# The opening and the last expert of an attention and mixture-of-experts kernel: where the first four heads are stacked, who makes the mask terms, and in what order the last down product runs

## What was changed

All four heads of the first group are now stacked by TensorE and ScalarE from selectors in four tiles that GpSimd fills (before: two heads, two tiles), and the reload of the first group from DRAM is gone. The integer mask of the first batch entry is turned into the mask term by two ScalarE passes a block, and VectorE does the subtraction for all four blocks, two before step 0 and two in steps 2 and 3 (before: GpSimd made two blocks and VectorE two, both passes). The projection of the second half of q moves from step -8 to step 1, those of k and v by one or two steps. TensorE gets 8 matmuls of filler at step -8, and a first q projection that waits for the transposed x one chunk at a time. In the last expert, the down product of the expert before is packed into the first four of eight iterations, its outputs are weighted and scattered from iteration 4 on, and the last down product is done one half of the tokens after the other, each half in its own bank.

```diff
--- before.py
+++ after.py
@@ -44,16 +44,17 @@
 BY_VECTOR = (1, 3, 6, 8, 12, 14)
 
 
-WARM = {"start": 15, "norm": 12, "softmax": 0}
-
-
-BY_TENSOR = 2
+WARM = {"start": 15, "scores": 8, "norm": 12, "softmax": 0}
+
+
+BY_TENSOR = 4
 
 
 START = [(-15, "k", 0, "dve", 3), (-13, "xT", 0, "act", 4), (-13, "xT", 1, "act", 5), (-11, "q", 0, "dve", 6),
-         (-10, "sk", 0, "act", 3), (-9, "sk", 1, "act", 4), (-8, "q", 1, "dve", 0), (-7, "sq", 0, "act", 5),
-         (-6, "sq", 1, "act", 6)]
-START_LATER = [(2, "k", 1, "dve"), (5, "v", 0, "dve"), (8, "v", 1, "dve"), (11, "v", 2, "dve"), (14, "v", 3, "dve")]
+         (-10, "sk", 0, "act", 3), (-9, "sk", 1, "act", 4), (-7, "sq", 0, "act", 5), (-6, "sq", 1, "act", 6),
+         (2, "sk", 2, "act", 6), (3, "sq", 2, "act", 6), (4, "sk", 3, "act", 6), (5, "sq", 3, "act", 6)]
+START_LATER = [(1, "q", 1, "dve"), (4, "k", 1, "dve"), (7, "v", 0, "dve"), (9, "v", 1, "dve"), (12, "v", 2, "dve"), (15, "v", 3, "dve")]
+FIRST_MASKS = [-11, -9, -4, -3]
 PROJECTIONS = [6, 8, 12, 15, 39, 42, 55, 57, 60, 63]
 FIRST_PROJECTIONS = [17, 19, 22, 26]
 DIVISION = 4
@@ -188,6 +189,7 @@
         stats = sb("stats", [P, QT, 6], F32, proj, "right")
         mv = sb("mv", [P, QT, 2], F32, proj, "right")
         rs = sb("rs", [P, 3, QT], F32, proj, "right")
+        big = sb("big", [P, 1], F32, proj, "right")
         us = sb("us", [P, S], F32, proj, "right")
         rc = sb("rc", [P, QT, 4], F32, proj, "right")
         o_sb = sb("o_sb", [P, QT, D], F32, proj, "right")
@@ -327,6 +329,12 @@
         ps_g = [ps_t[0], ps_t[1], ps_t[2], ps_u]
         ps_dn = [ps_d, ps_c]
 
+        def out_half(e, ch):
+
+            if e == E - 1:
+                return (ps_dn[e % 2], ps_t[0])[ch][:, D * ch:D * ch + D], E + ch
+            return ps_dn[e % 2][:, D * ch:D * ch + D], e + 1
+
         def low_part(eng, e, k, j):
 
             eng.wait_ge(s_whi, PIECES * e + j + 1)
@@ -368,7 +376,8 @@
         s_mask = [sem(f"mask_in{i}") for i in range(2)]
         s_adj = sem("adj_in")
         s_adj0 = [sem(f"first_adj_in{i}") for i in range(3)]
-        s_mask0 = [sem(f"first_mask_in{i}") for i in range(2)]
+        s_mask0 = [sem(f"first_mask_in{i}") for i in range(QT)]
+        s_amterm = sem("first_mask_terms_by_act")
         s_am0 = sem("first_am_by_vector")
         s_sel = sem("selectors_ready")
         s_bqk = sem("qk_bias_in")
@@ -434,13 +443,17 @@
         def mask_place(b, qt):
 
             n = QT * b + qt
-            if 2 <= n < QT:
-                return sp[SP_RING - 1 - n % 2], s_mask0[n - 2], 16
-            n -= 2 * (b > 0)
+            if b == 0:
+                return sp[SP_RING - 1 - n], s_mask0[n], 16
+            n -= QT
             return mk[n % 2], s_mask[n % 2], 16 * (n // 2 + 1)
 
-        selectors = [t[:, :].bitcast(BF16)[:, 0:3 * BY_TENSOR * 6 * DH].rearrange("p (k h c d) -> p k h c d", k=3, h=BY_TENSOR, d=DH)
-                     for t in (sp[SP_RING - 4], sp[SP_RING - 3])]
+        picks = [t[:, :].bitcast(BF16)[:, 0:3 * 2 * 6 * DH].rearrange("p (k h c d) -> p k h c d", k=3, h=2, d=DH)
+                 for t in pt[PT_RING - 4:PT_RING]]
+
+        def selector(which, h):
+
+            return picks[2 * (h // 2) + which], h % 2
 
         def bank(j):
             return (ps_m, ps_s[0], ps_s[1], ps_t[0], ps_t[1], ps_t[2], ps_u)[j.bank]
@@ -467,8 +480,8 @@
                 sp.dma_start(am[0][:, lo:hi, :], adj.rearrange("(n p) k -> p n k", p=P)[:, lo:hi, :]).then_inc(s_adj0[i], 16)
 
             def load_mask(b, qt):
-                if b:
-                    sp.wait_ge(s_am, QT * b + qt - 3)
+                if QT * b + qt >= QT + 2:
+                    sp.wait_ge(s_am, QT * b + qt - QT - 1)
                 to, signal, _ = mask_place(b, qt)
                 sp.dma_start(to[:, :].bitcast(I32), mask[b, P * qt:P * qt + P, :]).then_inc(signal, 16)
 
@@ -487,11 +500,10 @@
                     sp.wait_ge(s_stored[i], 16 * STORES[i] * (2 * b + g // 2 + 1))
                 if G >= QK_RING:
                     sp.wait_ge(s_score, 16 * (G - QK_RING + 1))
-                lo_h = 0 if G else BY_TENSOR
-                sp.dma_start(qs[G % QK_RING][:, lo_h:4, :], q_d[b, 4 * g + lo_h:4 * g + 4].rearrange("h k d t -> (k d) h t")).then_inc(s_qkin[G % QK_RING], 16)
+                sp.dma_start(qs[G % QK_RING][:, :, :], q_d[b, 4 * g:4 * g + 4].rearrange("h k d t -> (k d) h t")).then_inc(s_qkin[G % QK_RING], 16)
                 for lo, hi in PAIR_RUNS:
-                    src = k_d[b, 4 * g + lo_h:4 * g + 4, 0:hi - lo].rearrange("h k d t -> (k d) h t")
-                    sp.dma_start(ks[G % QK_RING][DH * lo:DH * hi, lo_h:4, :], src).then_inc(s_qkin[G % QK_RING], 16)
+                    src = k_d[b, 4 * g:4 * g + 4, 0:hi - lo].rearrange("h k d t -> (k d) h t")
+                    sp.dma_start(ks[G % QK_RING][DH * lo:DH * hi, :, :], src).then_inc(s_qkin[G % QK_RING], 16)
 
             load_x(0)
             sp.dma_start(wk[:, :, :], WkT.rearrange("(c p) f -> p c f", p=P)).then_inc(s_wk, 16)
@@ -517,8 +529,7 @@
                 if s == -1:
                     store_parts(0, 1)
                     store_parts(0, 0)
-                    for G in range(2):
-                        load_qk(G)
+                    load_qk(1)
                     for k in range(2, 4):
                         store_parts(0, k)
                     load_qk(2)
@@ -591,20 +602,24 @@
             pool.affine_select(out=ident[:, :], in_=ident[:, :], compare_op=ALU.not_equal, fill=1.0,
                                base=0, pattern=[[-1, P]], channel_multiplier=1).then_inc(s_ident, 1)
             pool.memset(half[:, :], -0.5).then_inc(s_setup, 1)
-            for t in (sp[SP_RING - 4], sp[SP_RING - 3]):
+            for t in pt[PT_RING - 4:PT_RING]:
                 i = pool.memset(t[:, :], 0.0)
             link(i)
             pool.wait_ge(s_ident, 1)
-            picked = ident[:, 0:BY_TENSOR * DH].rearrange("p (h d) -> p h d", d=DH)
-            for kind, (lo, hi) in enumerate(PAIR_RUNS):
-                pool.tensor_copy(selectors[0][:, kind, :, lo:hi, :], picked.unsqueeze(2).to_broadcast([P, BY_TENSOR, hi - lo, DH]))
-            for c, kind in enumerate(K_PART):
-                last = pool.tensor_copy(selectors[1][:, kind, :, c, :], picked)
-            last.then_inc(s_sel, 1)
+            for pair in range(2):
+                picked = ident[:, 2 * DH * pair:2 * DH * pair + 2 * DH].rearrange("p (h d) -> p h d", d=DH)
+                to_q, to_k = picks[2 * pair], picks[2 * pair + 1]
+                for kind, (lo, hi) in enumerate(PAIR_RUNS):
+                    pool.tensor_copy(to_q[:, kind, :, lo:hi, :], picked.unsqueeze(2).to_broadcast([P, 2, hi - lo, DH]))
+                for c, kind in enumerate(K_PART):
+                    last = pool.tensor_copy(to_k[:, kind, :, c, :], picked)
+                last.then_inc(s_sel, 1)
+                if pair == 0:
+                    pool.memset(big[:, :], MASKED).then_inc(s_setup, 1)
             for i in range(2):
                 link(pool.memset(va[i][:, :, :, DH:32], 0.0))
                 pool.memset(va[i][:, :, :, DH:DH + 1], 1.0).then_inc(s_setup, 1)
-            pool.wait_ge(s_setup, 3)
+            pool.wait_ge(s_setup, 4)
 
             def rstd(n):
 
@@ -630,9 +645,7 @@
 
                 m, signal, count = mask_place(b, qt)
                 pool.wait_ge(signal, count)
-                if b == 0:
-                    pool.wait_ge(s_adj0[qt], 16)
-                elif qt == 0:
+                if qt == 0:
                     pool.wait_ge(s_adj, 16 * b)
                 a = am[b % 2][:, qt, :]
                 link(pool.tensor_scalar(m[:, :], m[:, :].bitcast(I32), 0.0, MASKED, ALU.is_equal, ALU.mult))
@@ -702,8 +715,6 @@
                     link(pool.affine_select(out=earlier[:, :], in_=same_e[:, :], compare_op=ALU.is_gt, fill=0.0,
                                             base=0, pattern=[[1, P]], channel_multiplier=-1))
                 if s == -1:
-                    for qt in range(2):
-                        build_am(0, qt)
                     for k in range(2, 4):
                         split(0, k)
                 if s == 20:
@@ -829,7 +840,19 @@
                     if n == 4 * B - 1:
                         shared_hidden_high(n)
 
+            def mask_term(qt):
+
+                m, signal, count = mask_place(0, qt)
+                act.wait_ge(signal, count)
+                if qt == 0:
+                    act.wait_ge(s_setup, 4)
+                act.activation(m[:, :], m[:, :].bitcast(I32), ACT.Abs).then_inc(s_amterm, 1)
+                act.wait_ge(s_amterm, 2 * qt + 1)
+                act.activation(m[:, :], m[:, :], ACT.Relu, bias=big[:, 0:1], scale=-MASKED).then_inc(s_amterm, 1)
+
             for s in range(FIRST, LAST):
+                if s in FIRST_MASKS:
+                    mask_term(FIRST_MASKS.index(s))
                 if 0 <= s - 1 < UNITS:
                     exp(s - 1)
```

(72 more changed lines are left out.)

## What the kernel has to compute

```python
# attention of one batch entry, H = 16, D = 16
Q, K, V = heads(layernorm(x), Wq, bq), heads(ctx, Wk, bk), heads(ctx, Wv, bv)
scores = einsum('bhqd,bhkd->bhqk', Q, K) / sqrt(D) + adj
scores = where(mask == 0, -inf, scores)
x = x + einsum('bse,ef->bsf', softmax(scores) @ V, Wo.T) + bo
# experts, C = 256 tokens of each
scores = softmax(flat_x @ gate_w.T).T
topk_weight, topk_idx = top_k(scores, C)
xg = flat_x[topk_idx]
h = gelu(xg @ Wg[e].T) * (xg @ Wu[e].T)
out.at[topk_idx].add(topk_weight * (h @ Wd[e].T))   # plus a shared expert
x = x + out
```

## Baseline

| | |
|---|---|
| time, median of 3 | 787.5 us |
| the profiled execution's own time | 786.11 us |
| its span in the profile | 784.3 us |
| granted TensorE clock, mean | 0.973 |
| TensorE (matmul) busy | 722.7 us, 92% |
| VectorE busy | 611.2 us, 78% |
| ScalarE busy | 498.0 us, 64% |
| GpSimd busy | 261.5 us, 33% |

### Profiler output for the unedited kernel

The page is one execution under the profiler, slowest core; times in us unless marked ns, Lnnn a source line. Parts: engine busy times, 40 slices in busy tenths (PEclk is TensorE's granted clock), DMA queues, the critical chain, the costliest instruction groups (busy, mean ns, idle before and its releaser), DMA issues.

```text
span 784.3 us, 15104 instructions
## 1 busy us (share of the span) xinstructions
PE 722.7 (92%) x5322; PEld 579.0 (74%) x5322; DVE 611.2 (78%) x1439; ACT 498.0 (64%) x838; POOL 261.5 (33%) x249
## 2 busy tenths in 40 slices
PE   7789999999999999898699778999999999999993
PEld 5445665556565756555578668999999999999992
DVE  6778987889778787874677863988888888888750
ACT  1678898778887798883224222676667766666651
POOL 6437607160435500004133332133333333333313
PEclk9999999999999999999689898999999999999997
DMA  7584465142442330002500005676767777776522
GB/s 254 162 236 121 110 166 130 49 128 73 117 128 73 71 67 2 28 1 81 188 0 28 27 28 183 208 205 200 210 207 208 209 205 205 204 213 189 161 42 27
DMA packets 78366, 100.82 MB, mean 129 GB/s; under 512 B 5728, under 2 KB 55264, under 8 KB 78304
## 3 DMA queue, kind: packets, MB, share of 16 engines
q1 hardware_dynamic: 72160, 91.65, 39.0%
q0 software_dynamic: 6144, 8.39, 6.1%
HBM read 82.20 MB, written 17.83 MB: 128 GB/s over the span
## 4 chain that ended last, share of the span: by engine, by line
PE 72%; DVE 11%; issue 6%; DMA 3%; POOL 3%; SPq 2%; ACT 2%; DVEq 0%; ACTq 0%; POOLq 0%
PE ps_t L1237 9%; PE ps_t L1315 7%; PE ps_u L1248 7%; PE ps_t L1316 7%; PE ps_t L1317 7%; PE ps_s L1227 5%; PE ps_s L1429 4%; PE ps_s L1431 4%; PE ps_s L1430 4%; PE ps_m L1270 2%; PE ps_u L1315 2%; PE ps_u L1316 2%; PE ps_u L1317 2%; DVE pt L932 2%; DVE sp L924 2%
## 5 line engine op out<-in xcount | busy, mean ns | idle before, releaser
L759 ACT ACTIVATE sp<-sp,mn 128x512 f32<-128x512 f32 x256 | 180.8, 720 | 56.6 <-DVE mn L924 55.2
L924 DVE CUSTOM_DVE_ANT_0 sp<-ps_s,am 128x512 f32<-128x512 f32 x256 | 171.8, 685 | 56.1 <-PE ps_s L1227 55.4
L1237 PEld LDWEIGHTS ps_t<-ident,sp 128*128 128x128 f32 x1024 | 124.6, 142 | 53.3 <-issue 25.1
L1237 PE MATMUL ps_t<-ident,sp 128*128 128x128 f32 x1024 | 156.1, 275 | 7.1 <-DVE pt L932 3.8
L1315 PE MATMUL ps_t<-x_hi,w_hi 128*128 128x256 f32 x384 | 111.4, 290 | 2.9 <-DVE x_lo L1163 2.9
L1316 PE MATMUL ps_t<-x_lo,w_hi 128*128 128x256 f32 x384 | 108.7, 283 | 0.0
L1317 PE MATMUL ps_t<-x_hi,w_lo 128*128 128x256 f32 x384 | 108.6, 283 | 0.0
L1227 PE MATMUL ps_s<-ks,qs 96*128 96x512 bf16 x256 | 97.8, 385 | 3.4 <-DMA ks<-k_parts 3.3
L766 ACT ACTIVATE pt<-ps_t 128x512 f32<-128x512 f32 x160 | 93.5, 585 | 9.1 <-PE ps_u L1248 8.6
L730 POOL DMA_INDIRECT xg<-xn_rows,idx x32 | 37.9, 1186 | 173.2 <-DVE wt L1158 168.1
L891 ACT ACTIVATE gl<-ps_t 128x256 f32<-128x256 f32 x96 | 36.8, 383 | 72.3 <-PE ps_t L1317 71.4
(11 more groups left out here) (225 smaller groups left out, 1550.1 us busy)
## 6 DMA issues: line engine op xcount, KB each, us to landing
raw<-in_WgT SPq DMA_DIRECT2D x32, 512.0 KB, 4.0
raw<-in_WuT SPq DMA_DIRECT2D x32, 512.0 KB, 3.7
wd<-in_WdT SPq DMA_DIRECT2D x32, 512.0 KB, 4.3
q_stacks<-parts SPq DMA_DIRECT2D x48, 128.0 KB
qs<-q_stacks SPq DMA_DIRECT2D x15, 384.0 KB, 4.6
mk<-in_mask SPq DMA_DIRECT2D x14, 256.0 KB, 6.0
k_parts<-parts SPq DMA_DIRECT2D x24, 128.0 KB
am<-in_adj SPq DMA_DIRECT2D x3, 1024.0 KB, 7.6
```

Source lines behind the costliest of these rows:

```text
L759: act.activation(sp[u % SP_RING][:, :], sp[u % SP_RING][:, :], ACT.Exp, bias=mn[:, u % SP_RING:u % SP_RING + 1], scale=-1.0).then_inc(s_ex ...
L924: dve.tensor_tensor_reduce(sp[u % SP_RING][:, :], ps_s[u % 3][:, :], am[b % 2][:, qt, :], 1.0, LARGEST, ALU.add, ALU.min, mn[:, u % SP_RIN ...
L1237: i = pe.transpose(ps_t[s % 3][:, P * qt:P * qt + P], sp[(4 * h + qt) % SP_RING][:, P * kt:P * kt + P], ident[:, :])
```

## A guess before measuring

TensorE was taken to bound the kernel almost everywhere, leaving the opening's waits and the tail: 787.5 - 3.3 (tail) + 1.5 (opening) = 785.7 us, range 780.5 to 789.8.

## Measured

New time over old: 1.0054, so slower.

The changed kernel takes 790.98 us (median of 19 runs, 785.44 to 795.26) against 786.52 us (19 runs, 784.12 to 791.57). The ratio is 1.0054, interval 1.0034 to 1.0073: about 4.2 us slower, and outside the forecast range. The profiled execution took 789.54 us, 1.4 us less than the median, with a span of 787.8 us (before: 784.3).

A forecast was written before the change was run, and what follows sets the result against it.

The forecast's parts named there:

- The end of the kernel: Tail behind the last down product: last scatter follows the second half's weighting, at 771.45 instead of 774.75, 3.3 us off.
- The removed reload wait: Opening: four heads from TensorE remove the 3.27 us wait for ks, which comes back at the second entry's context.
- The delay of the split: Opening: GpSimd's split waits for the fourth head's stack to be emptied, starting at 29 instead of 26.15 us.
- VectorE's shorter chain makes good: Opening: GpSimd's two more memsets (1 us) and selector copies push the normalisation back; VectorE's shorter chain offsets that.
- The discount on the opening: Opening: plus 1.5 us was taken, though the context was put 2.5 us later, since the copies may come sooner.
- the context's delay: Opening: second entry's context, loaded behind the second half's stores, comes 2.5 us later than 56.00, and TensorE waits.
- The rival of 790.5 us: Opening and tail: context 2.5 to 3 us late, TensorE's clock lower, tail gives half; about 790.5 us, no separate chance.
- One way of two: Opening: the late split was said to delay TensorE through the second entry's context load, by 2.5 us.

## Review

### Why the prediction was wrong

Predicted were 785.7 us, 1.8 less than the 787.5 that the sum started from; the kernel takes 790.98, 4.2 us more than before by the ratio 1.0054. The main cause of the slower time is that GpSimd's split of the second half of q and k into bf16 parts now starts at 32.63 instead of 26.15 us, because it overwrites the parts from which TensorE is still stacking heads three and four. Moving only that start in the kernel before (32.63 us, all else as before) made it 1.0062 (1.0036 to 1.0087) of its time; giving the split its own tiles in the changed kernel, so that it need not wait for the stacks, brought that from 1.0054 to 0.9983 (0.9959 to 1.0007). With the end's gain of 3.4 us set against it, the opening lost 7.6 us by the ratios, of which the late split is 4.9 to 5.6. The 2 to 2.7 us left are within the noise of these differences (some 3 us either way), and no run gives them a cause.

- **The end of the kernel: right.** Forecast was that the last scatter would follow ScalarE's last output instead of the scatter ahead of it, worth 3.3 us. With that part alone the kernel took 783.15 against 786.29 us, ratio 0.9957 (0.9936 to 0.9977), 3.4 us. The last scatter starts 0.75 us after the start of the last weighting; the forecast had 0.84. The forecast left out a wait of 0.4 us inside the last down product.
- **The removed reload wait: right that it goes, right that it is not kept.** The 3.27 us are gone from TensorE's timeline. With equally late splits, the kernel without the wait was 0.6 us behind the one with it at the first key product of the second entry (61.83 against 61.20 us); both waited there for the same load, the context of the second entry.
- **The delay of the split: right in mechanism, wrong in size; this is the step that failed.** The prediction added up ScalarE's work from 19.3 us to the copy of the fourth head's stack, which frees the parts for the split (10.1 us; that gives 29.4, and it wrote 29) and had the split start 2.85 us late and the context 2.5 us late. They were 6.5 and 5.8 us late. The term left out is the waiting between ScalarE's pieces of work: it stood 2.1 us (0.41, 1.14 and 0.53) for minima whose score blocks waited in TensorE's queue behind stack products, which in turn waited (2.02 and 0.30 us) for ScalarE to empty the one PSUM bank that all four use. Besides, ScalarE's first stack copy started at 20.70 us in the profiled execution, because TensorE's first q projection ran at a lower clock there (3.22 us, granted clock 0.72). In the changed kernel with only the context's load issued earlier, whose opening is the same up to there, it took 1.96 us (1.00), the copy started at 19.44, near the forecast 19.3, and the split at 31.38: still 5.2 us late.
- **"VectorE's shorter chain makes good" GpSimd's longer set-up: right only while the clock holds.** GpSimd's root came at 9.17 instead of 7.34 us, and TensorE idled some 2.6 us for the normalised x. With the q projection at 1.96 us the first score came at 20.18 us, 0.8 us before that of the kernel before (20.94); with it at 3.22 us, in the changed kernel's own profile, at 21.43, 0.5 us behind. Moving two fills behind the root (transposes 1.3 us earlier) left the kernel at 1.0041 (1.002 to 1.0063), not to be told from 1.0054; in that profile the clock fell later, between 24 and 30 us, and took 1.7 us back.
- **The discount on the opening: wrong.** The sum had 2.5 us for the context's delay and then took 1.5, "since the copies may come sooner"; no row supported that. Measured at the first key product of the second entry it was 5.8 us, 4.3 more than the term. The rival of 790.5 us (2.5 to 3 us of delay stand, TensorE's clock falls after the longer idle time, and the end gives half) was near the time by luck: the delay was twice as large and the end gave all of its 3.3 us. The clock did fall in the changed kernel's profile, but not in every execution.
- **One way of two was seen.** The prediction followed the split to the context's load only. With that load moved ahead of ten others and the split left late, TensorE still came to the key product 2.1 us later than before the change (58.15, not 56.00), though that run's split began 1.25 us sooner than the changed kernel's: GpSimd works in order, its second root stood behind the split, VectorE behind the root, and TensorE 3.1 us behind both, at 43.8 us in the changed kernel.

The sum in the traces of the kernel before and of the changed one: plus 5.8 us at the key product and at the end of attention, plus some 0.5 between there and the last expert, plus 0.6 inside it (0.4 of it the wait named above), minus 3.4 behind the last down product; the last scatter starts at 778.27 instead of 774.75, plus 3.5 us. The 0.5 us has no cause in the change that a run shows: with the last expert's part alone, whose code up to there is that of the kernel before, the same stretch also took 0.4 us longer.

The split itself is slow where it is. On GpSimd one subtraction of 128x512 took 1.16 us, and on VectorE 0.69. The Trainium skill, page GPSIMD Engine Reference, section Engine selection, advises against GpSimd for elementwise work and puts two-input operations at about twice VectorE's time; in this trace it is 1.7 times. No run here moved the split to VectorE.

### What to carry to other kernels

Before moving a consumer of a tile later, list who overwrites that tile and follow each of them to its last effect: here four small stack products in steps 2 to 5 held a tile, and a second engine's whole list of work, its DMAs and a normalisation stood behind that. A time for "this engine gets there" can't be added up from its own instructions when it hands buffers back and forth with another; count the round trips of the shared bank. The largest new idle row (3.1 us) and the row on the chain (2.3 us) can be two results of one delay: with the 2.3 us removed alone, the 3.1 us stayed. And before a row of one execution is put down to the change, look whether the clock was the same in the two that are compared; here that alone moved the first score by 1.25 us.

### What the runs showed of the hardware

TensorE's clock makes the same opening differ by more than 1 us from one execution to another. After an idle time of 2.6 us the same four matmuls of the q projection took 3.22 us in the changed kernel (granted clock 0.72 from 14 to 18 us) and 1.96 us in the run with the context's load moved (1.00), though the two kernels are the same up to there:

```profile
12.29 1.09 PE L1284 MATMUL ps_t<-ident,xn 128*128 128x128 f32 x8 [2.62 <-DVE xn L990]
13.72 1.96 PE L1295 MATMUL ps_u<-xlnT,w_q 128*128 128x512 f32 x4 [0.34 <-ACT xlnT L786]
...
20.18 0.38 PE L1252 MATMUL ps_s<-ks,qs 96*128 96x512 bf16 x1
```

The first score of the kernel before:

```profile
20.94 0.59 PE L1227 MATMUL ps_s<-ks,qs 96*128 96x512 bf16 x2
```

A mean of 0.72 over a stretch is part at 2.4 GHz and part at 1.2. The Trainium skill, page TensorE: Matmul & The Clock Gate, Part 1, What's actually happening, lists these two as the idle and the busy clock, and says that one kernel's count of slow matmuls at its start differs from run to run; these two rows agree. Nor does the same idle time decide it later on: after the wait of 2.02 us the clock stayed at 1.00 in the changed kernel (24 to 30 us) and was 0.72 in the kernel with the fills moved. It fits, but was not tested, that the changed kernel's times spread wider (785.44 to 795.26 us) than those of before (784.12 to 791.57): between 9 and 62 us its trace has four TensorE waits of 2 us or more (2.57, 2.02, 3.13, 2.33), that of the kernel before one (3.27), and after some of them the clock was lower (0.63 from 44 to 48 us, behind the wait of 3.13).
